# Softmax denominators of an attention kernel: one round of ones products a pair in place of two, with further additions on VectorE

**Profile.** How to read it: one execution, slowest core, us unless ns; L and a number is a source line. 1 busy time by engine, 2 the same in 40 slices (tenths; PEclk the granted TensorE clock), 3 DMA queues, 4 the chain that set the end, 5 groups by cost and what they waited for, 6 DMA issues and landing times. The chain is left out here.

```text
span 1073.6 us, 15789 instructions
## 1 busy us (share of the span) xinstructions
PE 1019.8 (95%) x5592; PEld 612.8 (57%) x5592; DVE 777.9 (72%) x1140; ACT 525.4 (49%) x759; POOL 354.6 (33%) x276
## 2 busy tenths in 40 slices
PE   4599999999999999999999999999999878999998
PEld 3455455555555555555555555555554356888886
DVE  5498888877888888888888777778778855545422
ACT  5455455555555555655555555555555532222221
POOL 4464534332323222323222211332111145445443
PEclk9899999999999999999999999999999999999999
DMA  6344223332322232323222223322222354332321
GB/s 170 115 137 115 83 85 99 99 96 78 90 65 89 65 90 70 102 80 95 85 70 85 60 80 91 88 79 80 80 60 61 100 181 181 119 109 89 109 108 40
DMA packets 69371, 101.43 MB, mean 94 GB/s; under 512 B 22000, under 2 KB 44784, under 8 KB 67248
## 3 DMA queue, kind: packets, MB, share of 16 engines
q1 hardware_dynamic: 69296, 100.46, 30.8%
HBM read 70.54 MB, written 10.75 MB: 76 GB/s over the span
## 5 line engine op out<-in xcount | busy, mean ns | idle before, releaser
L1026 ACT ACTIVATE probs<-score_ps 128x1024 f32<-128x1024 f32 x256 | 248.8, 1025 | 202.6 <-PE score_ps L835 202.5
L1231 DVE TENSOR_SCALAR probs<-probs 128x1024 f32<-128x1024 f32 x256 | 233.1, 932 | 142.1 <-ACT probs L1026 142.0
L848 PE MATMUL o_ps<-probs,v_sb 128*64 128x512 f32 x1024 | 249.5, 608 | 0.0
L1239 DVE TENSOR_TENSOR p_sum<-probs 128x1024 f32<-128x1024 f32 x128 | 164.7, 1287 | 3.3
L668 POOL TENSOR_TENSOR k_swap<-k_swap,sin_sb 128x1024 f32<-128x1024 f32 x31 | 89.0, 2870 | 189.9 <-DMA k_swap<-k 189.9
L848 PEld LDWEIGHTS o_ps<-probs,v_sb 128*64 128x64 f32 x1024 | 62.3, 136 | 113.1 <-issue 87.6
L835 PE MATMUL score_ps<-q_hi,k_hi 64*128 64x512 f32 x512 | 114.8, 444 | 1.2 <-DVE k_lo L1210 0.8
L1543 POOL TENSOR_TENSOR act_lo<-act,act_hi 128x512 fp32r<-128x512 f32 x64 | 82.6, 1292 | 99.1 <-ACT act_hi L1691 99.1
L835 PEld LDWEIGHTS score_ps<-q_hi,k_hi 64*128 64x128 f32 x512 | 48.3, 184 | 112.5 <-issue 104.5
L1775 DVE SCALAR_TENSOR_TENSOR act<-h_ps,sel_all 128x512 f32<-128x512 f32 x62 | 42.8, 691 | 94.6 <-PE h_ps L142 82.8
L1691 ACT CAST act_hi<-act 128x512 fp32r<-128x512 f32 x64 | 39.7, 622 | 139.5 <-DVE act L1775 139.5
(11 more groups left out here) (196 smaller groups left out, 1898.0 us busy)
## 6 DMA issues: line engine op xcount, KB each, us to landing
sel_all<-sel_dram SPq DMA_DIRECT2D x16, 1024.0 KB, 5.0
k_swap<-k SPq DMA_DIRECT2D x124, 128.0 KB, 2.3
w_hi<-packs_hi SPq DMA_DIRECT2D x26, 384.0 KB, 3.9
w_lo<-packs_lo SPq DMA_DIRECT2D x26, 384.0 KB, 4.4
den<-inv_dram SPq DMA_DIRECT2D x64, 128.0 KB, 2.8
ctx_raw<-ctx SPq DMA_DIRECT2D x24, 128.0 KB, 2.2
packs_hi<-w_hi SPq DMA_DIRECT2D x8, 384.0 KB, 3.3
packs_lo<-w_lo SPq DMA_DIRECT2D x8, 384.0 KB, 3.6
```

What stands on the lines that cost most here:

```text
L848: mm = pe.matmul(o_ps[DH * h:DH * h + DH, :], v_sb[n // 2 % 2][:, at:at + DH], probs[s % RING][:, h, :], start=(s == 0), stop=(s == STEPS ...
L1026: act.activation(probs[s % RING][:], score_ps[s % 2][:], ACT.Exp, scale=DH ** -0.5).then_inc(exp_done, 1)
L1231: dve.tensor_scalar(probs[s % RING][:], probs[s % RING][:], CLIP_HI, CLIP_LO, ALU.min, ALU.max).then_inc(clipped, 1)
L1239: dve.tensor_tensor(p_sum[m][:], first, second, ALU.add).then_inc(summed_up, 1)
```

**Old kernel.**

| what | value |
|---|---|
| median of 3 runs (lowest to highest) | 1074.72 us (1074.5 to 1076.34) |
| the profiled execution: time, span | 1075.38 us, 1073.6 us |
| TensorE busy, share of the span | 1019.8 us, 95% |
| VectorE busy, share of the span | 777.9 us, 72% |
| one pair in the middle: 22 copies of the denominators begin from 215.2 to 747.0 us | 531.8 / 21 = 25.3 us |
| ones products: 512 matmul records of 604 ns, busy time with overlap counted once | 68.2 us |
| sum of two tiles of probabilities (`p_sum`), 128 of them | 1287 ns each |

**Computes.**

```python
attn = jnp.einsum('bhnd,bhsd->bhns', q, k) * scale
attn = jnp.clip(attn, -11.0, 11.0)
attn = jax.nn.softmax(attn, axis=-1)
out = jnp.einsum('bhns,bhsd->bhnd', attn, v)
out = out.transpose(0, 2, 1, 3).reshape(b, n, INNER)
x = x + (out @ Wo + bo)
...
x = x + _L0_ffn_ref(_layernorm(x, axis=-1), expert_sel, keys, values)
```

**Change tried.** The two sums of two tiles of a half pair are added on VectorE to a sum of four, in place in `p_sum[1]` or `p_sum[3]`. The first such addition stands after the scaling of the outputs in macro 3, the second in macro 0 of the next pair, after the clip of step 1. TensorE then makes one round of four ones products a pair, in macro 0 of the next pair, where the second round was. The round at the end of macro 3 is gone.

```diff
-            def denominators(n, part):
-                pe.wait_ge(summed_up, MACROS * n + 2 * part + 2)
-                if part == 0:
-                    pe.wait_ge(ones_ready, 1)
-                    wait(pe, den_evac, n)
-                    wait(pe, y_added, 2 * (n - 1))
+            def denominators(n):
+                pe.wait_ge(quads_up, 2 * n + 2)
+                pe.wait_ge(ones_ready, 1)
+                wait(pe, den_evac, n)
+                wait(pe, y_added, 2 * (n - 1))
                 for e in range(2):
                     for h in range(2):
                         at = DH * h + QUAD * e
-                        mm = pe.matmul(side_ps[at:at + QUAD, :], ones[:], p_sum[2 * part + e][:, h, :],
-                                       start=(part == 0), stop=(part == 1))
+                        mm = pe.matmul(side_ps[at:at + QUAD, :], ones[:], p_sum[2 * e + 1][:, h, :],
+                                       start=True, stop=True)
                 mm.then_inc(den_ready, 1)
...
                         attend(n - 1, STEPS - 2)
                         attend(n - 1, STEPS - 1)
-                        denominators(n - 1, 1)
-                    if m == 3:
-                        denominators(n, 0)
+                        denominators(n - 1)
...
-                act.wait_ge(den_ready, 2 * n + 2)
+                act.wait_ge(den_ready, n + 1)
...
             def sum_up(n, m):
                 dve.wait_ge(clipped, STEPS * n + 2 * m + 2)
-                wait(dve, den_ready, 2 * n - 1 + m // 2)
+                if m % 2 == 1:
+                    wait(dve, den_ready, n)
                 first, second = (probs[(2 * m + j) % RING][:] for j in range(2))
                 dve.tensor_tensor(p_sum[m][:], first, second, ALU.add).then_inc(summed_up, 1)
+
+            def sum_quad(n, half):
+                dve.wait_ge(summed_up, MACROS * n + 2 * half + 2)
+                first, second = p_sum[2 * half], p_sum[2 * half + 1]
+                dve.tensor_tensor(second[:], first[:], second[:], ALU.add).then_inc(quads_up, 1)
...
                     clip(n, 2 * m + 1)
                     if m == 1 and p < NPAIR:
                         split_q(p)
+                    if m == 0 and n > 0:
+                        sum_quad(n - 1, 1)
                     sum_up(n, m)
...
                     if m == 3:
                         if n > 0:
                             scale_o(dve, sh, n - 1)
+                        sum_quad(n, 0)
```

More of the change, by code:

```diff
@@ L371, in attention_phase @@
         summed_up = sem("summed_up")
+        quads_up = sem("quads_up")
         pv_done = sem("pv_done")
@@ L961, in _ @@
             attend(NPAIR - 1, STEPS - 1)
-            denominators(NPAIR - 1, 1)
+            denominators(NPAIR - 1)
             pack_ready(NPAIR - 2 + WO_LAG)
@@ L1353, in _ @@
                 iteration(n)
+            sum_quad(NPAIR - 1, 1)
             split_o(dve, sh, NPAIR - 2, 0)
```

**Predicted.** TensorE was taken to bound the pairs, with VectorE just keeping up. From 1074.7 us, 31.7 us of ones rounds came off, 4 us of new waits and 1 us for the first pairs were added: 1048 us, 8 in 10 between 1042 and 1058.

**Outcome.** The kernel now needs 1.5% less time.

The changed kernel took 1059.72 us (median of 4 runs, 1057.72 to 1061.27) beside 1074.61 us of the kernel before (4 runs). The ratio is 0.9854, with a 95% interval of 0.9837 to 0.9871. By the ratio the kernel is 15.7 us faster, by the two medians 14.9 us, where 31.7 us of ones products left TensorE's stream. The profiled execution has a span of 1058.4 us.

A forecast was written before the change was run, and what follows sets the result against it.

The forecast's parts named there:

- TensorE bounds the pairs, and a round is worth 0.99 us: All pairs: TensorE is busy throughout 400 to 520 us; thirty-two rounds removed save 31.7 us, nearly all on the path.
- Two additions of 1.23 us a pair just fit into VectorE's pauses: Macros 0 and 3: 2.5 us of additions fill pauses of 1.13 and 2.73 us, leaving about 0.4 us.
- Some 0.1 to 0.2 us of new waits a pair, 4 us in all: At the output projection or ones round: waits where GpSimd's work stretches VectorE's, 4 us over 32 pairs.
- The granted clock stays as it is: TensorE in the pairs: granted clock read as 1.00 from 400 to 520 us; no term for a lower clock.
- 1 to 2 us of the saving lost in the first pairs: First pairs, TensorE busy 109.65 of 120 us: some saving may go into existing waits; 1 us in the sum.
- The way to a slower kernel, 1085 us: each pair stretched by a whole addition: Output addition and projection pushed 1.23 and 0.1 us each pair: 42 us added to 1043; slower had 5%.

**Why the prediction was wrong.**

The kernel was forecast at 1048 us, between 1042 and 1058, and took 1059.7 us. The main cause of the measured outcome: the change takes one round of ones products out of each pair, 0.99 us of TensorE, and this paid in full through most of the kernel; but 16 of its 64 additions on VectorE, those of the last eight pairs, made TensorE wait, and gave back some eight to ten of the 31.7 us. With these 16 left out the kernel took 1049.8 us and with all 64 left out 1048.4 us, against 1059.7 us as changed and 1074.6 us before.

- *TensorE bounds the pairs, and a round is worth 0.99 us.* Right for the middle. From pair 5 to pair 23 the change gained 18.1 us in 18 pairs; the same kernel without any addition gained 18.3. Not right for the end: from pair 23 to pair 31 even the kernel without any addition gained only 5.7 us, where eight rounds are 7.9.
- *Two additions of 1.23 us a pair just fit into VectorE's pauses.* Right for the middle, though not as it was reckoned. The additions took 1.22 us, and the first pause, of 1.13 us ahead of the clip of step 0, was used up. Of both pauses 0.4 us were to be left; ahead of the clip of step 2 a pause of 2.13 us stayed. Some 0.8 us of it VectorE made itself: its delay of the output's split held up ScalarE's copy for 2.99 us, and with it the exponential that VectorE waits for. The margin of the output addition ahead of the projection went from 0.28 to 0.18 us.
- *Some 0.1 to 0.2 us of new waits a pair, 4 us in all.* This is the step that failed. It took pairs of the middle for all 32, and the additions of the last eight alone cost some eight to ten us. Pairs 5 to 23 show 0.9 us of new waits in all; the last eight show 12.6 us of TensorE's waits against 4.3 before. In pairs 24 to 27 VectorE also prepares rows for the experts, and the addition stood ahead of the operation that frees a job bank: one wait of 2.46 us, beside 0.56 us with all additions left out. With four additions moved behind that work the wait was 0.76 us, and the kernel took 1054.7 us. Behind pairs 30 and 31 TensorE has nothing left to fill the time, and stands 3.4 and 2.6 us for the second addition. No row of either stretch was read for the forecast.
- *The granted clock stays as it is.* This was taken for granted without being said. Behind the waits of 2.46 and 3.37 us the clock was at 0.50 for 3.4 us each, worth up to 1.7 us each. From pair 23 to pair 31 the change lost 4.1 us where eight rounds are 7.9, so 12.0 us went missing; the two stretches and the 8.3 us of new waits make 11.7 of them. About 2 us of these waits came in the kernel without any addition too. The lower clock is no fixed part of the price: with the additions of the first 24 pairs left out, waits of the same length in the last eight were followed by the full clock, and these pairs lost 2.0 us instead of 4.1. Over the rest of the change's profiled execution, into the experts, records of the clock show 10.2 us more at 0.50, against 3.4 us in the kernel before.
- *1 to 2 us of the saving lost in the first pairs.* Not decided. The profiled execution of the change had lost 3.0 us by pair 5, but two kernels with the same additions there (the 16 late ones left out; four moved) had lost nothing: they stood 6.0 us ahead, with six rounds saved. Executions differ by that much in the first pairs.
- *The way to a slower kernel, 1085 us: each pair stretched by a whole addition.* Waits as long as that came only where VectorE had other work or TensorE none, not in each pair.

By the medians 16.8 of the 31.7 us are missing: 10.0 came back with the 16 late additions left out, 1.3 more with all 64, and 5.5 were missing even then. Of these 5.5 a part is that the last pairs aren't bound by TensorE alone (5.7 us gained over the last eight pairs, not 7.9); the rest was not taken apart, and that kernel's runs spread over 3.8 us. Open, too, is what the 48 early additions cost: left out by themselves they gave back 4.2 us by the medians, though the traces show no gain from pair 5 to pair 23.

**What to carry to other kernels.**

When work moves from a full engine to one with idle time, look for the unusual iterations: count the target engine's work in the pairs that carry extra duties and in those at the end, where the full engine runs out of filling work. A pause in a trace is only slack as far as it doesn't end on something that the engine itself has delayed. Place added work behind whatever frees a buffer for the bottleneck: four additions put behind such work shortened a wait of 2.46 us to 0.76 us here, and the four pairs by 4.2 us.

**What the runs showed of the hardware.**

- A short wait can cost more than its length. Behind an idle stretch of 2.46 us in the middle of full work TensorE ran 3.4 us at 1.2 GHz. In the kernel with the early additions left out, the same wait, of 2.44 us, was followed by the full clock. A wait of the same length in the kernel before, from 851.0 to 853.4 us, was followed by the full clock too, as the stretch behind it shows. Which of the two happens could not be told from these traces.

```profile
851.00:853.40 2.40, 0.03 (x1) 0.04 (x1) 2.37 (x4) 2.13 (x3) 1.49 (x1) 1.00 0.00 0
853.40:857.00 3.60, 3.60 (x19) 1.67 (x21) 2.94 (x4) 0.00 (x0) 0.00 (x0) 1.00 0.10 30
```

- Executions of one program spread by several us: seven of the kernel before lay within 4.2 us, four of the kernel with four additions moved within 5.5 us (1051.33 to 1056.83). In three of the kernels the time went with the mean granted clock of the execution: as changed, 1057.72 us at 0.991, 1059.23 at 0.987, 1060.22 at 0.982 and 1061.27 at 0.981; with the 16 late additions left out, 1046.94 us at 0.992, 1049.40 at 0.990, 1050.13 at 0.988 and 1055.40 at 0.983; without any addition, from 1046.81 at 0.990 to 1050.57 at 0.985. At like clocks the first two lie 5 to 11 us apart. In the other kernels the order of the times was not that of the clocks.
